# TensorE makes products that nobody reads, ahead of attention and in each turn of it

## The chip, the cores and the metric

The kernel runs on one core of one Trainium2 chip. The metric is device microseconds of one launch; smaller is better. Engines are named as the profile names them: PE (TensorE, with PEld for its weight loads), DVE (VectorE), ACT (ScalarE), POOL (GpSimd), SP (SyncE, which here only issues DMAs).

## The reference

The input is 32 x 256 tokens of 128 channels (8192 tokens). Three residual steps follow one another: half a mixture-of-experts feed-forward network (FFN), attention, and the same FFN again. Each starts with a layer norm.

```python
x = x + 0.5 * ffn(layernorm(x))
x = x + attn(layernorm(x))
x = x + 0.5 * ffn(layernorm(x))
```

In the FFN each token goes to one of 8 experts, the one with the largest of 8 gate logits; an expert is two dense layers (128 to 512, relu, 512 to 128) with biases. Attention has 16 heads of 8 channels. Within a segment of 256 tokens a head sees only every fourth token, and heads of the same residue modulo 4 (a class) see the same ones: 64 queries against 64 keys, softmax, and the context is added to the tokens that the class sees.

## The kernel before, in words

The order of the work is written out by hand, engine by engine: each engine has its own function, and semaphores tie the engines together. Engines execute their instructions in order.

*FFN.* VectorE normalizes and picks an expert for each token; PE counts ranks of tokens within an expert (`rank`, L1007, L1010, products of bfloat16 operands with a matrix of ones, `ones`, and a triangle, `tri`). POOL scatters the rows of x into HBM, sorted by expert (`sorted_rows`, L439, an indirect DMA of 128 rows each, 16 such DMAs for a group of 16 tiles). Then `experts(f, ...)` goes through 71 tiles of 128 sorted rows: SP loads rows and the expert's weights, PE transposes the rows (L1021) and multiplies with w1 (`hidden`, L1031) and w2 (`output`, L1042), ACT does relu (L476), DVE adds the residual (L786), POOL scatters the result back (L447). f is 0 for the first FFN and 1 for the second.

*Attention.* After the first FFN, SP waits until its last scatter has landed and loads x again (`x_sb`, L407), in 16 chunks of 4 tiles. Attention then runs in turns, `for j in STEPS: attention_step(j)` with j from -3 to 17; the 16 chunks are worked on in a pipeline over the turns. In turn j PE's order is:

- projections of q, k, v for chunk j+2 (L1080), into `bank[1]`, once ACT has taken the q and k blocks of the chunk before (`q_ready`, `k_ready`)
- gate logits of the second FFN for chunk j-2 (L997), and in turns 7, 11 and 15 the ranks of a group of tokens (L1007)
- scores of chunk j+1 (L1101), when q and k of it are ready
- transposes of x for chunk j+3 (L977)
- transposes of the probabilities of chunk j (L1115), two groups of four, into `bank[6]` and `bank[7]`
- transpose of the attended chunk j-1 (L1126)
- transposes of q and k of chunk j+2 (L1132), when DVE has added their bias (`qk_ready`)
- context of chunk j (L1143), group by group as ACT has copied the transposed probabilities (`probsT_copied`)

ACT scales the projections (L497), copies x transposed (L468), copies the transposed probabilities (`probsT`, L507, one copy for each group), then q (L511) and k, spread by head (L513), and does exp (L523). DVE takes the row maximum (L856) and subtracts it (L858), adds biases to q and k (L867) and v (L884), and divides the context by its sum (L825, L827), adds it to x (L835) and takes moments (L586) for the second FFN. A group of 16 tiles of the second FFN is complete after every fourth chunk; three turns later DVE places its rows (L681 to L691), and POOL starts its 16 scatters.

The wait that sets the place of the transposes of q and k, and the two waits of the context products:

```python
if 0 <= j + 2 < CHUNKS:
    pe.wait_ge(qk_ready, j + 3)
...
if 0 <= j < CHUNKS:
    pe.wait_ge(v_ready, j + 1)
    for s in range(2):
        pe.wait_ge(probsT_copied, 2 * j + s + 1)
```

Of the kernel before, what the change touches and what calls it, by code (L numbers as in the profile page):

```python
# [16 lines left out]
P = 128  # L17
# [35 lines left out]
def macaron_kernel(nc, x, w_qkv, b_qkv, gate_w, gate_b, w1, b1, w2, b2, consts, out):  # L53
# [4 lines left out]
    CHUNKS = TOKENS // (P * R)  # L58
# [13 lines left out]
    WORK = TILES + E - 1  # L72
# [61 lines left out]
    for f in range(2):  # L134
# [3 lines left out]
        ahead = (0, 14)[f]  # L138
        pool_order += early + outs[:ahead] + final + outs[ahead:]
    pool_no = {item: q for q, item in enumerate(pool_order)}  # L140

    RANK_TILE = 12
# [23 lines left out]
    with ExitStack() as ctx:  # L167
# [6 lines left out]
        bank = [ctx.enter_context(nc.psum_tensor(f"bank{i}", [P, 512], F32)) for i in range(2)]  # L174
# [13 lines left out]
        tri = sb("tri", [P, P], BF16)  # L188
        ones = sb("ones", [P, P], BF16)
# [109 lines left out]
        x_staged, xT_done, xT_copied = sem("x_staged"), sem("xT_done"), sem("xT_copied")  # L299
# [7 lines left out]
        probsT_done, probsT_copied = sem("probsT_done"), sem("probsT_copied")  # L307
# [659 lines left out]
        def _(pe):  # L967
# [46 lines left out]
            def experts(f, chores):  # L1014

                def transpose_x(i):
                    n = number(f, i)
                    pe.wait_ge(x_staged, n + 1)
                    if n >= 2:
                        pe.wait_ge(xT_copied, n - 1)  # L1020
                    nc.tensor.transpose(bank[6 + n % 2][:, 0:P], x_stage[:, n % DEEP, :], ident).then_inc(xT_done, 1)  # L1021

                def hidden(i):
                    n = number(f, i)
                    w = n % WEIGHT_SLOTS
                    pe.wait_ge(w_staged[w], 16 * (n // WEIGHT_SLOTS + 1))
                    pe.wait_ge(xT_copied, n + 1)
                    if n >= HIDDEN:
                        pe.wait_ge(relu_done, n + 1 - HIDDEN)
                    for c in range(HC):  # L1030
                        last = nc.tensor.matmul(bank[n % HIDDEN][:, c * P:(c + 1) * P],  # L1031
                                                stage_w[:, w, c * P:(c + 1) * P], xT[:, n % DEEP, :], start=True,
                                                stop=True)
                    last.then_inc(h_done, 1)

                def output(i):
                    n = number(f, i)
                    if n >= 2:
                        pe.wait_ge(y_summed, n - 1)
                    pe.wait_ge(relu_done, n + 1)  # L1040
                    for c in range(HC):
                        last = nc.tensor.matmul(bank[4 + n % 2][:, 0:D], hT[:, n % HIDDEN, c, :],  # L1042
                                                w2_sb[:, bass.ds(expert[i], 1), c, :], start=(c == 0), stop=(c == HC - 1))
                    last.then_inc(y_done, 1)

                listed = {spans[k][0]: list_no[k] for k in spans if k[0] == f}
                expert = {}

                def load_experts(i):
                    if i in listed:  # L1050
                        pe.wait_ge(tabled, listed[i] + 1)
                    for j, value in enumerate(load4(pe, ENGINE.PE, expert_of[f], i, E - 1)):
                        expert[i + j] = value

                for i in range(AHEAD):
                    transpose_x(i)
                for i in range(WORK):
                    hidden(i)
                    if i + AHEAD < WORK:
                        transpose_x(i + AHEAD)  # L1060
                    if i >= AHEAD:
                        output(i - AHEAD)
                    if i % QUAD == 0:
                        load_experts(i)
                    if i in chores:
                        chores[i]()
                for i in range(WORK - AHEAD, WORK):
                    output(i)

            def attention_step(j):  # L1070

                if 0 <= j + 2 < CHUNKS:
                    n = j + 2
                    m = stream_no["attn", n]
                    pe.wait_ge(xc_copied, m + 1)
                    if n >= 1:
                        pe.wait_ge(q_ready, n)
                        pe.wait_ge(k_ready, n)
                    for r in range(R):
                        last = nc.tensor.matmul(bank[1][:, r * QKVG:(r + 1) * QKVG], xc_T[:, m % 2, r, :],  # L1080
                                                wqkv_c[:, r, :], start=True, stop=True)
                    last.then_inc(qkv_done, 1)

                if 0 <= j - 2:
                    pe.wait_ge(shifted, 2 * min(j + 1, CHUNKS))
                    gate_attended(j - 2)
                for g in range(LAST):
                    if j == sum(groups[1, g]) + 3:
                        rank((1, g))

                if 0 <= j + 1 < CHUNKS:
                    n = j + 1
                    pe.wait_ge(q_ready, n + 1)
                    pe.wait_ge(k_ready, n + 1)
                    if n >= 1:
                        pe.wait_ge(shifted, 2 * n)
                    for r in range(R):
                        rows_r = slice(r * CLASS_CH, (r + 1) * CLASS_CH)
                        for b in range(2):
                            s = slice(b * SEQ, (b + 1) * SEQ)  # L1100
                            last = nc.tensor.matmul(classes[s, r, 0:CLASS_HEADS * SEQ], q_T[rows_r, s],  # L1101
                                                    k_by_head[rows_r, :, s], start=True, stop=True)
                    last.then_inc(scores_done, 1)

                if j + 3 < CHUNKS:
                    transpose_chunk("attn", j + 3)

                if 0 <= j < CHUNKS:
                    if j >= 1:
                        pe.wait_ge(ctx_used, j)  # L1110
                    for s in range(2):
                        pe.wait_ge(exp_done, 2 * j + s + 1)
                        for u in range(4):
                            r, w = 2 * s + u // 2, u % 2
                            last = nc.tensor.transpose(bank[6 + s][:, u * P:(u + 1) * P],  # L1115
                                                       probs[:, j % 2, r, w * P:(w + 1) * P], ident)
                        last.then_inc(probsT_done, 1)

                if 0 <= j - 1 < CHUNKS:

                    c = j - 1
                    pe.wait_ge(ctx_used, c + 1)
                    pe.wait_ge(xc_copied, CHUNKS + min(CHUNKS, j + 4))
                    if c >= 1:
                        pe.wait_ge(att_T_copied, c)
                    nc.tensor.transpose(bank[0][:, 0:P], attended[:, c % 2].rearrange("p h d -> p (h d)"),  # L1126
                                        ident).then_inc(att_T_done, 1)

                if 0 <= j + 2 < CHUNKS:
                    pe.wait_ge(qk_ready, j + 3)  # L1130
                    for s in range(2):
                        last = nc.tensor.transpose(bank[1][:, s * P:(s + 1) * P],  # L1132
                                                   qk[:, s, :, :].rearrange("p r n -> p (r n)"), ident)
                    last.then_inc(qkT_done, 1)
# [5 lines that stand above are left out]
                        for u in range(4 * s, 4 * s + 4):  # L1140
                            for b in range(2):
                                q = slice(b * SEQ, (b + 1) * SEQ)
                                last = nc.tensor.matmul(bank[6][q, u * PAIR:(u + 1) * PAIR], probsT[:, u, q],  # L1143
                                                        v_pairs[:, j % V_SLOTS, u // ROWS, u % ROWS, b, :],
                                                        start=True, stop=True)
                    last.then_inc(ctx_done, 1)
# [6 lines left out]
                             stop=True).then_inc(means_done, 1)  # L1153
# [12 lines left out]
            rank((0, 3))  # L1166
            pe.wait_ge(w2_loaded, 16)
            experts(0, {})
            pe.wait_ge(centred, 3)
            pe.wait_ge(blocks_cleared, 2 + 2 * V_SLOTS)  # L1170
            for j in STEPS:
# [43 lines left out]
```

## Time and profile before

| | us |
|---|---|
| median of 3 runs | 640.47 |
| lowest and highest run | 640.43 and 644.39 |
| the profiled execution | 640.94 |
| its span, from the first to the last instruction | 639.1 |
| first FFN and what is ahead of it | 0 to 273 |
| attention | 282.7 to 449 |
| second FFN, from its first transpose (partly beside scatters) | 449.7 to 639 |

The page says that PE is busy for 72% of the span, DVE for 50%, ACT for 43%, POOL for 42%. A share of the whole span says little here, since the three parts have different limits: attention is read by itself.
### The profile page before, as it was taken

Reading aid. Unit: us, or ns where it says so; the run is one execution under the profiler, and the core shown is the slowest. Engines: PE = TensorE matmul, PEld = TensorE weight load, DVE = VectorE, ACT = ScalarE, POOL = GpSimd, SP = SyncE. Lnnn points to the kernel's source line nnn. Section 1 sums busy time; section 2 is a strip of 40 time slices with the busy share of each in tenths; the row PEclk is TensorE's granted clock in tenths of the full one; section 3 lists DMA queues with packets and bytes.
Section 4 is the critical chain, followed back from the end, with each engine's and each line's share of the span. In section 5 each row is a group of like instructions: output and inputs, shape, how many; then the busy total and the mean of one; then the engine's idle time right before and its main releaser. Section 6 shows DMA issues by size and latency. Waiting matters only on the chain.

```text
span 639.1 us, 13269 instructions
## 1 busy us (share of the span) xinstructions
PE 458.9 (72%) x3914; PEld 424.6 (66%) x3914; DVE 317.5 (50%) x1229; ACT 273.3 (43%) x862; POOL 266.3 (42%) x288
## 2 busy tenths in 40 slices
PE   2971505089996999937788578548589429969995
PEld 2971504089996999925677436436589429969995
DVE  2640651056663664515799537836266125435552
ACT  1310100055653564616798626514155126535662
POOL 1166277634553445430000530632734754525554
PEclk9555555589998999966797857755679859979998
DMA  9923312156764876246000100322246426558750
GB/s 242 356 61 134 105 57 73 52 180 219 267 248 136 294 240 211 99 133 153 2 3 2 40 32 1 124 67 72 77 160 238 137 88 226 194 166 286 240 206 23
DMA packets 73189, 90.22 MB, mean 141 GB/s; under 512 B 11517, under 2 KB 49666, under 8 KB 72992
## 3 DMA queue, kind: packets, MB, share of 16 engines
q1 hardware_dynamic: 63760, 71.24, 33.5%
q0 software_dynamic: 8640, 17.52, 8.4%
q10 hardware_dynamic: 720, 0.60, 0.4%
q8 instruction: 35, 0.57, 0.4%
q14 instruction: 34, 0.28, 0.1%
HBM read 23.82 MB, written 19.62 MB: 68 GB/s over the span
## 4 chain that ended last, share of the span: by engine, by line
PE 56%; DVE 12%; issue 12%; another core or an unknown queue 9%; DMA 3%; ACT 3%; SPq 3%; POOL 1%; ACTq 0%; POOLq 0%; DVEq 0%
PE classes L1042 19%; PE bank L1031 14%; PE classes L1031 6%; PE classes L987 3%; PE bank L1021 3%; PE bank L977 2%; PE bank L1080 2%; DVE row_max L856 2%; DVE probs L858 2%; PE classes L1101 1%; DVE stats_sb L586 1%; ACT k_by_head L513 1%; PE bank L1143 1%; DMA bqkv_sb<-in_b_qkv 1%
## 5 line engine op out<-in xcount | busy, mean ns | idle before, releaser
L439 POOL DMA_INDIRECT sorted_rows<-x_sb,rows x128 | 123.7, 967 | 203.0 <-DVE rows L691 161.2
L476 ACT ACTIVATE hT<-bank,stage_w 128x128 f32<-128x128 f32 x380 | 108.4, 372 | 130.6 <-PE bank L1031 71.6
L1042 PE MATMUL classes<-w_sb,hT 128*128 x1136 | 157.8, 284 | 7.0 <-issue 6.5
L1042 PEld LDWEIGHTS classes<-w_sb,hT 128*128 128x128 f32 x1136 | 145.5, 201 | 8.5 <-issue 8.5
L1031 PE MATMUL bank<-xT,stage_w 128*128 128x128 f32 x760 | 108.4, 289 | 38.0 <-issue 36.8
L1031 PEld LDWEIGHTS bank<-xT,stage_w 128*128 128x128 f32 x760 | 99.4, 204 | 40.5 <-issue 40.3
L770 DVE COPY xT<-bank 128x128 f32<-128x128 f32 x142 | 41.0, 290 | 140.8 <-PE bank L1021 70.3
L447 POOL DMA_INDIRECT x<-y_rows,tile_rows x71 | 69.9, 984 | 82.8 <-DVE y_rows L794 36.4
L447 POOL DMA_INDIRECT out_x<-y_rows,tile_rows x71 | 70.1, 987 | 82.1 <-DVE y_rows L786 54.2
L476 ACT ACTIVATE hT<-classes,stage_w 128x128 f32<-128x128 f32 x188 | 53.8, 370 | 84.1 <-PE classes L1031 36.1
L1031 PE MATMUL classes<-xT,stage_w 128*128 128x128 f32 x376 | 53.5, 288 | 8.6 <-issue 8.6
L786 DVE SCALAR_TENSOR_TENSOR y_rows<-classes,residual 128x128 f32<-128x128 f32 x142 | 41.2, 290 | 36.6 <-PE classes L1042 16.4
L1021 PE MATMUL bank<-cst,x_stage 128*128 128x128 f32 x142 | 41.3, 293 | 22.7 <-DVE x_stage L763 20.6
L763 DVE TENSOR_SCALAR x_stage<-tile_rows 128x128 f32<-128x128 f32 x142 | 48.4, 347 | 16.9 <-DMA tile_rows<-sorted_rows 15.9
L1031 PEld LDWEIGHTS classes<-xT,stage_w 128*128 128x128 f32 x376 | 49.1, 204 | 9.5 <-issue 9.5
L468 ACT ACTIVATE xc_T<-bank 128x512 f32<-128x512 f32 x32 | 19.0, 600 | 65.4 <-PE bank L977 38.9
L1080 PE MATMUL bank<-wqkv_c,xc_T 128*128 128x104 f32 x128 | 26.5, 347 | 22.6 <-issue 14.7
L987 PEld LDWEIGHTS classes<-gate_c,xc_T 128*128 128x128 f32 x128 | 27.0, 312 | 20.8 <-issue 11.7
L778 DVE SCALAR_TENSOR_TENSOR residual<-stage_w,tile_rows 128x128 f32<-128x128 f32 x142 | 40.5, 285 | 0.2
L987 PE MATMUL classes<-gate_c,xc_T 128*128 128x8 f32 x128 | 26.1, 334 | 19.6 <-ACT xc_T L468 10.0
L1080 PEld LDWEIGHTS bank<-wqkv_c,xc_T 128*128 128x128 f32 x128 | 22.3, 250 | 25.6 <-issue 24.4
L1021 PEld LDWEIGHTS bank<-cst,x_stage 128*128 128x128 f32 x142 | 21.6, 152 | 23.0 <-issue 12.7
(114 smaller groups left out, 522.4 us busy)
## 6 DMA issues: line engine op xcount, KB each, us to landing
stage_w<-w_pack SPq DMA_DIRECT2D x142, 322.0 KB
tile_rows<-sorted_rows SPq DMA_DIRECT2D x142, 68.0 KB
x_sb<-x SPq DMA_DIRECT2D x16, 268.0 KB, 5.2
x_sb<-in_x SPq DMA_DIRECT2D x16, 256.0 KB, 5.4
w_pack<-in_w SPq DMA_DIRECT2D x1, 2048.0 KB
w_sb<-in_w SPq DMA_DIRECT2D x1, 2048.0 KB, 12.6
sorted_rows<-x_sb,rows POOLq DMA_INDIRECT x128
sorted_rows<-filler SPq DMA_DIRECT2D x17, 68.0 KB
```

The costliest lines, as they stand in the source:

```text
L439: pool.indirect_dma_start(out=sorted_rows, out_offset=bass.IndirectOffsetOnAxis(ap=rows[k][:, t:t + 1], axis=0), in_=x_sb[:, groups[k][0] ...
L447: pool.indirect_dma_start(out=(x1, out)[f], out_offset=bass.IndirectOffsetOnAxis(ap=tile_no[:, s, :], axis=0), in_=y_rows[:, s, 0:(OUT_W, ...
L476: last = nc.scalar.activation(hT[:, n % HIDDEN, c, :], bank[n % HIDDEN][:, c * P:(c + 1) * P], ACT.Relu, bias=stage_w[:, n % WEIGHT_SLOTS, ...
L763: nc.vector.tensor_scalar(x_stage[:, n % DEEP, :], tile_rows[:, s, 0:D], tile_rows[:, s, C_MEAN:C_MEAN + 1], tile_rows[:, s, C_RSTD:C_RSTD ...
L770: nc.vector.tensor_copy(xT[:, n % DEEP, :], bank[6 + n % 2][:, 0:P]).then_inc(xT_copied, 1)
L778: nc.vector.scalar_tensor_tensor(out=residual[:, n % 3, :], in0=stage_w[:, w, HID + HC:PACK], scalar=0.5, in1=tile_rows[:, s, 0:D], op0=AL ...
L786: nc.vector.scalar_tensor_tensor(out=y_rows[:, s, 0:D], in0=bank[4 + n % 2][:, 0:D], scalar=0.5, in1=residual[:, n % 3, :], op0=ALU.mult, ...
L987: last = nc.tensor.matmul(logits_bank(k)[:, t * E:(t + 1) * E], xc_T[:, n % 2, r, :], gate_c[:], start=True, stop=True)
L1021: nc.tensor.transpose(bank[6 + n % 2][:, 0:P], x_stage[:, n % DEEP, :], ident).then_inc(xT_done, 1)
L1031: last = nc.tensor.matmul(bank[n % HIDDEN][:, c * P:(c + 1) * P], stage_w[:, w, c * P:(c + 1) * P], xT[:, n % DEEP, :], start=True, stop=True)
L1042: last = nc.tensor.matmul(bank[4 + n % 2][:, 0:D], hT[:, n % HIDDEN, c, :], w2_sb[:, bass.ds(expert[i], 1), c, :], start=(c == 0), stop=(c ...
L1080: last = nc.tensor.matmul(bank[1][:, r * QKVG:(r + 1) * QKVG], xc_T[:, m % 2, r, :], wqkv_c[:, r, :], start=True, stop=True)
```

## The change

The new function `keep_busy(n)` issues n products of 512 columns on PE: the weights are `ones`, the moving operand is `tri` four times over, both bfloat16, and the result goes to `bank[7]`, where nothing reads it. It is called in two places: 40 products after the last tile of the first FFN, ahead of attention, and 3 products in each of the turns 0 to 15, between the transpose of the attended chunk and the transposes of q and k. In the second place PE first waits until ACT has copied both groups of transposed probabilities, since the second one lies in `bank[7]`.

```diff
+    START_WARMERS, WARMERS = 40, 3
...
+            def keep_busy(n):
+
+                for _ in range(n):
+                    nc.tensor.matmul(bank[7][:, 0:512], ones[:], tri[:].unsqueeze(1).to_broadcast([P, 512 // P, P]),
+                                     start=True, stop=True, skip_group_check=True)
...
                     nc.tensor.transpose(bank[0][:, 0:P], attended[:, c % 2].rearrange("p h d -> p (h d)"),
                                         ident).then_inc(att_T_done, 1)
+
+                if 0 <= j < CHUNKS:
+                    pe.wait_ge(probsT_copied, 2 * j + 2)
+                    keep_busy(WARMERS)
 
                 if 0 <= j + 2 < CHUNKS:
                     pe.wait_ge(qk_ready, j + 3)
...
             experts(0, {})
+            pe.wait_ge(xT_copied, WORK)
+            keep_busy(START_WARMERS)
             pe.wait_ge(centred, 3)
```

PE's order between the first FFN and attention, before: the last product of the FFN (with w_sb) and the first transposes of attention (of x_sb); `cst` holds the identity.

```order
L1042 MATMUL classes<-w_sb,hT 128x128
L977 MATMUL bank<-cst,x_sb 128x128 [waits x_loaded0,xc_copied,blocks_cleared,centred]
L977 MATMUL bank<-cst,x_sb 128x128 x3
L1080 MATMUL bank<-wqkv_c,xc_T 128x104 [waits xc_copied]
L1080 MATMUL bank<-wqkv_c,xc_T 128x104 x3
```

The same place in the changed program, whose line numbers are 3 higher up to L1069 and 9 to 15 higher behind it:

```order
L1045 MATMUL classes<-w_sb,hT 128x128
L1076 MATMUL bank<-tri,ones 128x512 [waits xT_copied]
L1076 MATMUL bank<-tri,ones 128x512 x39
L980 MATMUL bank<-cst,x_sb 128x128 [waits x_loaded0,xc_copied,blocks_cleared,centred]
L980 MATMUL bank<-cst,x_sb 128x128 x3
L1089 MATMUL bank<-wqkv_c,xc_T 128x104 [waits xc_copied]
L1089 MATMUL bank<-wqkv_c,xc_T 128x104 x3
```

Forty rows have come in between; they wait for a semaphore of the FFN and not for x.

PE's order in turn 3, before: the end of the turn, from the transposes of the probabilities on.

```order
L1115 MATMUL bank<-cst,probs 128x128 [waits exp_done,ctx_used]
L1115 MATMUL bank<-cst,probs 128x128 x3
L1115 MATMUL bank<-cst,probs 128x128 [waits exp_done]
L1115 MATMUL bank<-cst,probs 128x128 x3
L1126 MATMUL bank<-cst,attended 128x128 [waits att_T_copied,xc_copied,ctx_used]
L1132 MATMUL bank<-cst,qk 128x128 [waits qk_ready]
L1132 MATMUL bank<-cst,qk 128x128
L1143 MATMUL bank<-v_pairs,probsT 64x18 [waits probsT_copied,v_ready]
L1143 MATMUL bank<-v_pairs,probsT 64x18 x7
L1143 MATMUL bank<-v_pairs,probsT 64x18 [waits probsT_copied]
L1143 MATMUL bank<-v_pairs,probsT 64x18 x7
```

The same place in the changed program:

```order
L1124 MATMUL bank<-cst,probs 128x128 [waits exp_done]
L1124 MATMUL bank<-cst,probs 128x128 x3
L1135 MATMUL bank<-cst,attended 128x128 [waits att_T_copied,xc_copied,ctx_used]
L1076 MATMUL bank<-tri,ones 128x512 [waits probsT_copied]
L1076 MATMUL bank<-tri,ones 128x512 x2
L1145 MATMUL bank<-cst,qk 128x128 [waits qk_ready]
L1145 MATMUL bank<-cst,qk 128x128
L1156 MATMUL bank<-v_pairs,probsT 64x18 [waits probsT_copied,v_ready]
L1156 MATMUL bank<-v_pairs,probsT 64x18 x7
L1156 MATMUL bank<-v_pairs,probsT 64x18 [waits probsT_copied]
L1156 MATMUL bank<-v_pairs,probsT 64x18 x7
```

The wait for the copied probabilities now stands ahead of the transposes of q and k too, and no longer only ahead of the context products. Nothing else moves on PE, and no row of the other engines differs.

## Rows read from the trace of the kernel before

**Rows 1.** The page's part 2: the granted clock in 40 slices of the span.
```profile
PEclk9555555589998999966797857755679859979998
```

**Rows 2.** Windows: busy us (instructions) of PE, PEld, DVE, ACT, POOL; clock, DMA, GB/s.
```profile
282.70:355.30 72.60, 58.04 (x662) 46.52 (x665) 54.32 (x170) 56.29 (x161) 0.00 (x0) 0.80 0.21 56
355.30:378.00 22.70, 12.84 (x86) 6.85 (x87) 5.97 (x20) 6.89 (x18) 15.41 (x16) 0.66 0.14 49
378.00:402.50 24.50, 20.83 (x234) 16.76 (x241) 20.19 (x65) 17.18 (x50) 0.00 (x0) 0.76 0.01 1
402.50:425.60 23.10, 8.02 (x71) 6.57 (x71) 10.01 (x37) 6.87 (x18) 15.50 (x16) 0.60 0.30 107
425.60:442.50 16.90, 15.49 (x150) 12.46 (x149) 15.11 (x48) 9.34 (x22) 0.00 (x0) 0.50 0.29 90
```

**Rows 3.** Timeline, the end of the first stall: start, us, what, [idle before, released by].
```profile
378.05 0.26 DVE L825 RECIPROCAL inv_sum<-bank 128x16 f32<-128x16 f32 x1 [15.94 <-remote]
```

**Rows 4.** Timeline, turns 3 and 4, PE and ACT.
```profile
323.80 1.08 ACT L507 ACTIVATE probsT<-bank 128x512 f32<-128x512 f32 x2
...
324.59 0.44 PE L1132 MATMUL bank<-cst,qk 128*128 128x128 f32 x2 [0.29 <-DVE qk L867]
...
325.24 1.14 ACT L513 ACTIVATE k_by_head<-bank,cst 128x128 f32<-128x128 f32 x4
...
326.52 1.11 PE L1080 MATMUL bank<-wqkv_c,xc_T 128*128 128x104 f32 x8 [0.45 <-ACT k_by_head L513]
...
327.72 0.69 PE L1101 MATMUL classes<-k_by_head,q_T 32*64 32x256 f32 x16
...
330.32 0.44 PE L1132 MATMUL bank<-cst,qk 128*128 128x128 f32 x2 [0.29 <-DVE qk L867]
```

**Rows 5.** Groups by form, 348.4 to 349.4 us, ranking products: busy us, mean ns.
```profile
L1007 PE MATMUL classes<-onehot,ones 128*128 128x120 bf16 x1 | 0.2, 213 | 0.0
...
L1007 PE MATMUL classes<-onehot,ones 128*128 128x8 bf16 x1 | 0.2, 166 | 0.0
```

**Rows 6.** Timeline, the opening of attention on PE.
```profile
282.74 1.08 PE L977 MATMUL bank<-cst,x_sb 128*128 128x128 f32 x4 [9.60 <-DMA x_sb<-x]
...
290.53 2.01 PE L1080 MATMUL bank<-wqkv_c,xc_T 128*128 128x104 f32 x8 [1.49 <-ACT k_by_head L513]
...
292.47 1.16 PE L1101 MATMUL classes<-k_by_head,q_T 32*64 32x256 f32 x16
```

**Rows 7.** Windows: where the clock falls and where it is low.
```profile
277.00:278.00 1.00, 0.00 (x0) 0.00 (x0) 0.00 (x0) 0.00 (x0) 0.81 (x1) 0.64 0.02 1
294.00:298.00 4.00, 1.54 (x10) 1.03 (x9) 3.53 (x9) 2.56 (x7) 0.00 (x0) 0.93 0.46 119
...
312.00:318.00 6.00, 6.00 (x54) 5.14 (x53) 4.10 (x15) 4.78 (x13) 0.00 (x0) 0.50 0.00 0
...
339.00:345.00 6.00, 5.71 (x37) 4.92 (x38) 5.57 (x20) 4.73 (x12) 0.00 (x0) 0.50 0.01 3
390.00:396.00 6.00, 5.66 (x60) 5.29 (x61) 4.08 (x14) 3.64 (x13) 0.00 (x0) 0.50 0.01 3
```

**Rows 8.** Timeline, turns 1 and 2: the copies and the transposes of q and k.
```profile
308.92 1.12 ACT L507 ACTIVATE probsT<-bank 128x512 f32<-128x512 f32 x2
...
310.89 0.44 PE L1132 MATMUL bank<-cst,qk 128*128 128x128 f32 x2 [1.38 <-DVE qk L867]
...
318.36 1.08 ACT L507 ACTIVATE probsT<-bank 128x512 f32<-128x512 f32 x2 [0.26 <-PE bank L1115]
...
318.72 0.38 PE L1132 MATMUL bank<-cst,qk 128*128 128x128 f32 x2
```

**Rows 9.** Timeline, turn 14, ahead of the third scatter run.
```profile
435.09 1.97 PE L1115 MATMUL bank<-cst,probs 128*128 128x128 f32 x8 [1.03 <-DVE attended L827]
...
437.10 0.60 ACT L507 ACTIVATE probsT<-bank 128x512 f32<-128x512 f32 x1 [0.26 <-PE bank L1115]
437.20 1.90 PE L1143 MATMUL bank<-v_pairs,probsT 128*64 128x18 f32 x32
```

## The prediction

> **What bounds the kernel now.** I read the clock row of the page first, since the added work can act only through TensorE: the granted clock is 0.5 or near 1.0, and in the middle of the span, where attention stands, it goes back and forth [rows 1]. Then I cut attention into stretches with the busy-time view [rows 2]. From 282.7 to 355.3 us it runs at a mean clock of 0.80 with POOL idle. From 355.3 to 378.0 and from 402.5 to 425.6 POOL issues 16 scatters each, and there PE is busy only 12.84 of 22.70 and 8.02 of 23.10 us. In these two stretches everything else comes nearly to rest: the first VectorE instruction after the first one waited 15.94 us for nothing that the profile names [rows 3]. So a scatter run has a length of its own, some 23 us, and what the change gains or loses inside it is lost to the run. Three stretches remain where a turn of attention sets the pace: 282.7 to 355.3 (A), 378.0 to 402.5 (B), and 425.6 to 442.5 (C, clock 0.50, PE busy 15.49 of 16.90 us) [rows 2].
>
> Last I read one turn at full clock in the timeline [rows 4]. ScalarE's copies of the transposed probabilities (L507) run from 323.80 for 1.08 us. PE's transposes of q and k (L1132) start at 324.59, before the copies are over; ScalarE then makes the k blocks (L513, end 326.38), and 0.14 us later PE starts the next projection (L1080, 1.11 us) and the scores (L1101, 0.69 us). The next L1132 starts at 330.32, so a turn takes 5.73 us, and L1132 to L513 to L1080 to L1101 stands in its cycle. The reader is to see that what delays L1132 by a microsecond delays the turn by about as much.
>
> **The change part by part.** Only PE's order differs; the other four engines' rows are the same.
>
> *Price of one product.* Shown with bfloat16 operands are the products that rank tokens: at full clock 120 columns take 213 ns and 8 columns 166 ns [rows 5], so a column costs 47/112 = 0.42 ns and 512 columns 0.215 us in a row of such products. That is 0.64 us for three, and twice that, 1.28 us, at clock 0.5 (estimates). Bounds: not under the 0.14 us per float32 pass of L1080 (1.11 us for 8) [rows 4], and not over the product's whole length taken without overlap, 166 + 504 x 0.42 = 378 ns.
>
> The Trainium skill (TensorE: Matmul & The Clock Gate, section "Back-to-back issue gap") puts a sustained stream of weight load and 512-column product pairs at about 131 ns each, well under what the slope per column gives here. By that figure 40 products would take 5.2 us and three 0.39 us, and the sum below would fall by some 2 us. The trace's slope is at odds with it, and I go by the trace.
>
> *The 40 products.* PE's last product of the first FFN ends 9.60 us before its first transpose of attention at 282.74 [rows 6]. 40 x 0.215 = 8.6 us fits in the gap, and only at the upper price of 0.378 us (15.1 us) would attention start 5.5 us late. I cost them at nothing; the cover is the wait for x_sb. What they can give: without them the clock falls between 277 and 278 us [rows 7] and attention opens at 0.5. On its chain stand a projection of 2.01 us and scores of 1.16 us [rows 6] that take 1.11 and 0.69 at full clock [rows 4]: 0.90 + 0.47, with half of the 1.08 us of L977 some 1.9 us. But the opening is sparse: from 294 to 298 us PE was busy 1.54 of 4 us and the clock fell again [rows 7]. Between 0 and 1.9 I take 0.6, nearer to nothing.
>
> *Three in each turn: what they cost.* They wait for both copies (L507) and stand ahead of L1132. So L1132 can start at the end of the copies + 0.14 + 0.64 us. The 0.14 is the gap after L513 [rows 4]. Queued behind them: L1132, the context products (L1143), the next L1080 and L1101; ScalarE waits for L1132, VectorE for L1143 and L1101.
> - Turn 3: 323.80 + 1.08 + 0.78 = 325.66 against 324.59: 1.1 us [rows 4]. Turn 4 repeats it.
> - Turn 1: 308.92 + 1.12 + 0.78 = 310.82 against 310.89, where L1132 waited for VectorE anyway: nothing. Turn 2: 318.36 + 1.08 + 0.78 = 320.22 against 318.72: 1.5 us [rows 8].
> - Turns 0, 5 and 6 I take like turn 3. Turn 7 ends in the scatter run. Stretch A: 1.5 + 5 x 1.1 = 7.0 us, between 0 (if ScalarE's queue hid them) and 7 x 1.5 = 10.5.
> - Stretch B: turn 9 costs 1.1, turn 10 is taken like turn 1: +1.1.
> - Stretch C: at clock 0.5 the context products of turn 14 move from 437.20 to 437.10 + 0.60 + 0.14 + 1.28 = 439.12, 1.9 us later [rows 9]; these stand before the ranking that starts the next scatters.
>
> *What they give.* A cold stretch of 6 us holds one projection and one scores group: 1.4 us, and up to 1.9 with L977; I take 1.7. In A the cold stretches 312 to 318 and 339 to 345 begin right after turn 1 and turn 5 [rows 7], that is where the new products stand, so both may go: -3.4. The one at 390 to 396 in B I take at half: -0.85. In C, at full clock, the products cost 0.64 instead of 1.28, and L1115 (1.97) and L1143 (1.90) [rows 9] would fall by nearly half, of which I count 1.7: the sum there is -0.5; cold it is +1.9. I take the middle, +0.7.
>
> *Sum.* A: 7.0 - 0.6 - 3.4 = +3.0. B: 1.1 - 0.85 = +0.25. C: +0.7. Together +4.0 us. The profiled execution took 640.94 us (span 639.1 and 1.84 around it), 0.47 over the median of 640.47; so 644.9 for such an execution and 644.5 for the median.
>
> **Rivals.**
> 1. *The clock stays up through all of attention.* For it: the new products come exactly into the gaps. Then A is 7.0 - 1.9 - 3 x 1.7 (the cold stretch behind the fall by 298 us too) = 0, B 1.1 - 1.7 = -0.6, C -0.5: -1.1 us, 639.4, not slower than before. It takes over once three products keep the clock up in the idle after L1132, and its end is further down if ScalarE hides part of the 1.1 us: with 0.5 us a turn instead, A falls by 3.6 and the time is 635.8. Against it: turns -2 and -1 have no products.
> 2. *The clock goes as before.* For it: PE was busy throughout 312 to 318 and for 15.49 of 16.90 us in C, and in both the clock stayed at 0.5 [rows 2, 7]. Then A +7.0, B +1.1, C +1.9: +10.0 us, 650.5.
> 3. *The scatter runs change.* The two stalls are 12 to 16 us long and their cause is not in the rows. If one less instruction fell into them, or PE's later instructions came to other places, one stall could go or a further one appear: 628 or 652.
>
> The Trainium skill (same page, section "What's actually happening") advises to count the ramp of the clock at under 1% of a typical span, which speaks against much gain from any such change. The cold stretches counted here (1.9, three of 1.7 in A, one in B, 2.4 in C) come to some 11 us, 1.7% of 639.1, so here the trace gives it more room, but it is a ceiling that the cost of the products has to be taken from.
>
> **How the numbers follow.** My forecast (641 to 648) has 0.45, of which a quarter lies over 1%; rival 1 has 0.25 (a fifth of it faster by over 1%); rival 2 has 0.2, all slower by over 1%; rival 3 has 0.1, more of it fast than slow. 1%, 6.4 us, is about what a measurement of this kernel can tell from no change. Faster by over 1%: 0.12; within: 0.55; slower: 0.33. The range 634 to 652 takes in rivals 1 and 2 and leaves out the far ends of rival 3; the forecast's own is 641 to 648.
>
> **What would show it.** In the timeline after: the 40 products end before x_sb lands and the first transpose is not late; in a turn at full clock L1132 starts some 0.8 us after the second copy's end and the turn takes 6.8 instead of 5.73 us; the cold stretches after turns 1 and 5 are gone; the first scatter run starts about 3 us later. Wrong would make it: turns near 5.7 us in spite of the products (they are hidden), a clock that stays at 0.5 in the same places, or a scatter run whose stall is gone.

## The result, and the profile after

The changed kernel took 649.07 us (median of 26 runs, 637.15 to 660.41) against 640.45 us before (26 runs, 630.36 to 644.58). The ratio is 1.0116, 95% interval 1.0065 to 1.0168: slower, by some 1%. (Ratios use only the runs near the fastest of their kernel, which leaves out most of after's, so they are not quotients of the medians, here 1.0135; the profiled execution of the wait-only kernel below lies outside too, and only single operations are read from it.) The profiled execution took 645.92 us, span 644.1, which is 5.0 over before's span of 639.1. The other 3.6 us between the medians are not in this profile.

I compare stretches by the first transpose of attention and the first scatter of each run. With A as in the prediction, and B and C from scatter run to scatter run, stalls included, before has 72.59, 47.17 and 40.07 us, after 76.81, 45.56 and 43.80. Attention starts 1.24 us earlier, and all that follows the third run's start is 0.1 us shorter. The difference is thus A and C: +4.22 and +3.73, with B at -1.61.

The page's part 2 of after, the granted clock, beside [rows 1]:
```profile
PEclk9999997579998999987997859655679859979999
```
Busy time in windows of after: the stretches of [rows 2] (us of PE, PEld, DVE, ACT, POOL with counts; clock, DMA share, GB/s).
```profile
281.50:358.30 76.80, 57.78 (x668) 43.53 (x668) 54.42 (x170) 55.02 (x159) 0.00 (x0) 0.89 0.20 52
358.30:380.50 22.20, 10.15 (x84) 7.94 (x85) 5.95 (x20) 8.14 (x21) 15.42 (x16) 0.64 0.15 51
380.50:403.87 23.37, 19.04 (x243) 14.79 (x244) 20.18 (x65) 16.58 (x49) 0.01 (x1) 0.90 0.01 1
403.87:426.80 22.93, 8.51 (x74) 5.97 (x72) 10.01 (x37) 6.12 (x18) 15.46 (x16) 0.61 0.30 107
426.80:447.67 20.87, 19.81 (x162) 14.82 (x162) 15.11 (x48) 10.65 (x25) 0.00 (x0) 0.50 0.25 74
```
The clock did rise in A, from 0.80 to 0.89, and in B from 0.76 to 0.90. A is longer all the same. C stays at 0.50. The windows that [rows 7] shows cold (clock 0.50), and a new cold one at 348:
```profile
312.00:318.00 6.00, 4.32 (x43) 3.22 (x44) 5.63 (x18) 5.24 (x13) 0.00 (x0) 1.00 0.01 3
339.00:345.00 6.00, 4.84 (x74) 3.89 (x72) 5.57 (x20) 5.49 (x16) 0.00 (x0) 1.00 0.01 3
348.00:354.00 6.00, 5.83 (x55) 4.98 (x54) 2.67 (x10) 2.66 (x11) 0.00 (x0) 0.50 0.02 4
390.00:396.00 6.00, 4.20 (x67) 3.00 (x51) 5.72 (x18) 4.87 (x17) 0.00 (x0) 1.00 0.00 0
```
From 301 to 347 the records show the full clock throughout, where before fell twice. Timeline of after on PE, the opening ([rows 6] before) and turns 3 and 4 ([rows 4]; L1145, L1156, L1089 and L1110 are before's L1132, L1143, L1080 and L1101):
```profile
271.79 8.80 PE L1076 MATMUL bank<-tri,ones 128*128 128x512 bf16 x40
281.50 0.63 PE L980 MATMUL bank<-cst,x_sb 128*128 128x128 f32 x4 [0.92 <-DMA x_sb<-x]
...
288.84 2.00 PE L1089 MATMUL bank<-wqkv_c,xc_T 128*128 128x104 f32 x8 [1.49 <-ACT k_by_head L516]
...
324.66 0.38 PE L1145 MATMUL bank<-cst,qk 128*128 128x128 f32 x2
...
327.73 0.69 PE L1110 MATMUL classes<-k_by_head,q_T 32*64 32x256 f32 x16
...
330.68 0.82 PE L1076 MATMUL bank<-tri,ones 128*128 128x512 bf16 x3 [0.63 <-ACT probsT L510]
331.33 0.38 PE L1145 MATMUL bank<-cst,qk 128*128 128x128 f32 x2
```
The 40 products end 0.92 us before x_sb lands, so the first transpose is not late; the second projection of the opening still takes 2.00 us, its length at 0.50. In the turn, PE stands still 0.63 us for the copies (L510), makes the three products in 0.65 us, and the turn is 331.33 - 324.66 = 6.67 us long against 5.73. Both the idle time and the products stand ahead of L1145 in the turn's cycle.

The end of the second scatter run and the turns behind it, timeline of after on PE ([rows 9] shows turn 14 of before); then DVE at the end of both stalls ([rows 3]):
```profile
425.39 0.19 PE L1156 MATMUL bank<-v_pairs,probsT 128*64 128x18 f32 x1 [2.52 <-issue]
426.79 2.02 PE L1089 MATMUL bank<-wqkv_c,xc_T 128*128 128x104 f32 x8 [1.21 <-issue]
428.61 0.51 PE L1000 MATMUL classes<-gate_by_class,att_T 128*128 128x32 f32 x2
429.05 1.16 PE L1110 MATMUL classes<-k_by_head,q_T 32*64 32x256 f32 x16
...
432.80 1.46 PE L1076 MATMUL bank<-tri,ones 128*128 128x512 bf16 x3 [0.48 <-ACT probsT L510]
434.05 0.63 PE L1145 MATMUL bank<-cst,qk 128*128 128x128 f32 x2
434.62 1.90 PE L1156 MATMUL bank<-v_pairs,probsT 128*64 128x18 f32 x32
...
440.91 1.46 PE L1076 MATMUL bank<-tri,ones 128*128 128x512 bf16 x3 [0.47 <-ACT probsT L510]
442.30 1.90 PE L1156 MATMUL bank<-v_pairs,probsT 128*64 128x18 f32 x32
```
```profile
381.15 0.26 DVE L828 RECIPROCAL inv_sum<-bank 128x16 f32<-128x16 f32 x1 [14.57 <-remote]
...
427.11 0.26 DVE L828 RECIPROCAL inv_sum<-bank 128x16 f32<-128x16 f32 x1 [12.40 <-remote]
```
Both runs are as long as before, 358.31 to 381.15 and 403.87 to 427.11 or 22.84 and 23.24 us (before 22.72 and 23.20). But in the second stall of before PE had made the next projections when VectorE's first instruction ended the stall at 425.70, and the scores start 0.54 us behind that; here nearly all of the projections come behind it, and the scores 1.94 us behind. The same place in the timeline of before on PE:
```profile
425.45 0.55 PE L1080 MATMUL bank<-wqkv_c,xc_T 128*128 128x104 f32 x2 [1.76 <-issue]
425.79 0.52 PE L997 MATMUL classes<-gate_by_class,att_T 128*128 128x32 f32 x2
426.24 1.16 PE L1101 MATMUL classes<-k_by_head,q_T 32*64 32x256 f32 x16
```
How the work got behind the stall shows at the start of the run. The ranking that starts the scatters stands ahead of the products in turn 11, and the transposes of q and k stand behind them. Timeline of PE and POOL, before and then after:
```profile
399.27 0.44 PE L1132 MATMUL bank<-cst,qk 128*128 128x128 f32 x2 [0.58 <-ACT probsT L507]
...
402.50 0.96 POOL L439 DMA_INDIRECT sorted_rows<-x_sb,rows  x1 [27.20 <-DVE rows L691]
...
410.41 0.69 PE L1132 MATMUL bank<-cst,qk 128*128 128x128 f32 x2 [0.70 <-issue]
```
```profile
401.36 0.38 PE L1145 MATMUL bank<-cst,qk 128*128 128x128 f32 x2
...
403.87 0.96 POOL L442 DMA_INDIRECT sorted_rows<-x_sb,rows  x1 [25.21 <-DVE rows L694]
...
415.20 0.64 PE L1145 MATMUL bank<-cst,qk 128*128 128x128 f32 x2
```
Before, these transposes start 3.23 us ahead of the run and the next ones 7.91 us into it; after, 2.51 us ahead and 11.33 us into it. In all profiles of this document without products of 512 columns ahead of them, the one with the bare wait too, it is 3.14 to 3.23 and 7.90 to 7.99 us, in all five with them 1.69 to 2.51 and 9.64 to 24.94 us.

### The profile page after: what moved, and what is told of

Read it like the earlier page. It is cut to its first block, busy times and chain, and to the rows that moved or that the text cites. A ratio compares the mean times of both kernels' runs of the same rounds, so it can differ in the third digit from the quotient of the medians.

```text
span 644.1 us, 13445 instructions
## 1 busy us (share of the span) xinstructions
PE 468.6 (73%) x4002; PEld 426.8 (66%) x4002; DVE 318.0 (49%) x1229; ACT 272.4 (42%) x862; POOL 266.2 (41%) x288
## 3 DMA queue, kind: packets, MB, share of 16 engines
q1 hardware_dynamic: 63760, 71.24, 33.2%
## 4 chain that ended last, share of the span: by engine, by line
PE 59%; issue 15%; ACT 9%; another core or an unknown queue 5%; DVE 5%; DMA 3%; SPq 2%; POOL 1%; ACTq 0%; POOLq 0%; DVEq 0%
PE classes L1045 19%; PE bank L1034 13%; PE classes L1034 7%; PE classes L990 3%; PE bank L1024 3%; PE bank L1076 2%; PE bank L1089 2%; PE bank L980 2%; ACT k_by_head L516 2%; PE bank L1124 2%; ACT probsT L510 2%; PE bank L1156 2%; PE classes L1110 1%; SPq L387 1%
## 5 line engine op out<-in xcount | busy, mean ns | idle before, releaser
L990 PEld LDWEIGHTS classes<-gate_c,xc_T 128*128 128x128 f32 x128 | 28.9, 332 | 18.0 <-issue 11.9
L990 PE MATMUL classes<-gate_c,xc_T 128*128 128x8 f32 x128 | 28.2, 351 | 16.0 <-issue 8.9
L1076 PE MATMUL bank<-tri,ones 128*128 128x512 bf16 x88 | 25.1, 422 | 15.2 <-ACT probsT L510 8.4
L1089 PE MATMUL bank<-wqkv_c,xc_T 128*128 128x104 f32 x128 | 22.5, 319 | 15.6 <-ACT k_by_head L516 7.6
```

Of the source, the lines that this page charges most:

```text
L990: last = nc.tensor.matmul(logits_bank(k)[:, t * E:(t + 1) * E], xc_T[:, n % 2, r, :], gate_c[:], start=True, stop=True)
L1076: nc.tensor.matmul(bank[7][:, 0:512], ones[:], tri[:].unsqueeze(1).to_broadcast([P, 512 // P, P]), start=True, stop=True, skip_group_check ...
```

## The experiments

Each ratio is to the kernel before on the same chip. "A" is the first transpose of attention to the first scatter run, "C after the stall" the second run's stall end to the third run, both in us and from the profiled execution; A of before is 72.59, and 73.71 in the control, so about 1 us of A is wander. The line of the transposes of q and k (L1132 in before, L1145 in after) has another number in some of these kernels: L1144, L1141 or L1151.

| run | median, us (before) | ratio (95%) | A | clock in A | C after the stall |
|---|---|---|---|---|---|
| before | 640.45 | | 72.59 | 0.80 | 16.87 |
| after | 649.07 (640.45) | 1.0116 (1.0065 to 1.0168) | 76.81 | 0.89 | 20.56 |
| e1_start_only | 645.25 (644.84) | 1.0074 (1.0032 to 1.0116) | 73.41 | 0.79 | 17.13 |
| e2_turns_only | 651.29 (644.84) | 1.0149 (1.0059 to 1.024) | 78.59 | 0.81 | 21.91 |
| e3_wait_only | 647.94 (644.84) | 1.0063 (0.9996 to 1.0131) | | | |
| e4_behind_context | 650.12 (644.84) | 1.0144 (1.0082 to 1.0206) | 74.22 | 0.84 | 18.53 |
| f0_before_again | 640.54 (640.21) | 0.9974 (0.9941 to 1.0008) | 73.71 | 0.77 | 16.88 |
| f1_six | 653.77 (640.21) | 1.0221 (1.0184 to 1.0259) | 81.56 | 0.90 | 20.50 |
| f2_not_in_last_turns | 648.87 (640.21) | 1.012 (1.007 to 1.0169) | 78.15 | 0.85 | 19.47 |
| f3_opening_and_behind_context | 639.4 (640.21) | 1.0019 (0.9981 to 1.0057) | 73.70 | 0.88 | 16.88 |
| g0_after_again | 655.52 (644.9) | 1.0189 (1.0136 to 1.0242) | 77.34 | 0.87 | 19.30 |
| g1_short_no_copy_wait | 643.96 (644.9) | 0.9948 (0.9902 to 0.9995) | 72.51 | 0.87 | 17.15 |
| g2_short_and_opening | 641.14 (644.9) | 0.9937 (0.9894 to 0.9979) | 71.24 | 0.90 | 17.13 |
| h0_short_and_opening_again | 642.5 (642.72) | 0.9976 (0.9938 to 1.0015) | 70.37 | 0.93 | 16.94 |

**The two halves apart.** First the 40 products alone:
```diff
-                if 0 <= j < CHUNKS:
-                    pe.wait_ge(probsT_copied, 2 * j + 2)
-                    keep_busy(WARMERS)
```

> Only the 40 products ahead of attention; none in the turns, and no wait there. Delay theory (what costs is that the transposes of q and k start later in each turn): 0 to 2 us faster than before, ratio 0.997 to 1.000; the first scatter run starts 71.5 to 72.6 us after the first transpose of attention (72.6 in before, 76.8 in the changed kernel). Start theory (the 40 products cost the time, by code or by the load of x beside them): slower than before by 5 us or more.

Then the three in each turn alone:
```diff
-            pe.wait_ge(xT_copied, WORK)
-            keep_busy(START_WARMERS)
```

> Only the three products in each turn, with their wait; none ahead of attention. Delay theory: as the changed kernel, 4 to 9 us slower than before, ratio 1.006 to 1.014; a turn at full clock takes 6.7 us (5.73 before). Start theory: as before within 2 us.

The turns alone do what the whole change does (A 78.59, turns 3 and 4 at 6.67 and 6.68 us), and the start alone leaves the turns of before (5.80 and 5.73) and A within the wander (73.41; 71.5 to 72.6 were expected). What the 40 give is 0.45 us by the first L1145, 288.51 - 283.35 = 5.16 us behind the first transpose against 5.61 in before, and nothing of it is left in A. Whether they cost something is not settled: the ratio of 1.0074 has an interval above 1, but the medians differ by only 0.4 us, and the runs of before on this chip spread from 635.09 to 649.86. The longer turns come from the products in the turns and their wait.

**The wait without the products.**
```diff
                 if 0 <= j < CHUNKS:
                     pe.wait_ge(probsT_copied, 2 * j + 2)
-                    keep_busy(WARMERS)
...
-            pe.wait_ge(xT_copied, WORK)
-            keep_busy(START_WARMERS)
```

> No products at all; only the wait for both copies ahead of the transposes of q and k. Delay theory: the transposes start at the end of the copies, 0.35 us later than before at full clock, so 6 turns x 0.35 = 2 us by the first scatter run and 2 to 3 us in all; the clock falls in the same places as before. Theory that PE's own time counts (products lengthen a turn wherever they stand): no difference from before.

Timeline on PE, the transposes behind the bare wait in two turns:
```profile
324.29 0.44 PE L1144 MATMUL bank<-cst,qk 128*128 128x128 f32 x2 [0.63 <-ACT probsT L510]
...
332.88 0.58 PE L1144 MATMUL bank<-cst,qk 128*128 128x128 f32 x2 [0.47 <-ACT probsT L510]
```
The wait alone leaves PE idle for 0.63 us and delays the transposes; this turn then took 8.59 us, with scores of 1.16 us, their length at the low clock, and the next, nearly all at full clock, 6.22, which is 0.49 over before. So about half of the 0.94 us may be the wait; that is one turn of one profile. Its 0.6% and the 1.5% of wait and products have intervals that overlap, so how the cost divides between the two is not settled by these totals.

**Twice the products.**
```diff
-    START_WARMERS, WARMERS = 40, 3
+    START_WARMERS, WARMERS = 40, 6
```

> Six products in each turn instead of three, at the place of the change. Delay theory: the transposes of q and k come 0.65 us later still, a turn at full clock takes 7.3 us (6.7 with three), the first scatter run comes 3.5 to 4 us later than with three (80 to 81 us after the first transpose), and the whole is 6 to 9 us slower than the changed kernel, ratio to before 1.018 to 1.028. Rival, that most of the cost is the wait and the products pay for themselves by the clock: within 2 us of the changed kernel.

Timeline on PE, turn 4; the turn before had L1145 at 330.62:
```profile
336.63 1.47 PE L1076 MATMUL bank<-tri,ones 128*128 128x512 bf16 x6 [0.63 <-ACT probsT L510]
337.94 0.38 PE L1145 MATMUL bank<-cst,qk 128*128 128x128 f32 x2
```
The turn is 7.32 us, 0.65 over that with three: as much as the first three take (331.33 - 330.68). A grew by 4.75 more at a clock that hardly differs (0.90 against 0.89), and the kernel is 13.6 us over before on its chip, where the change was 8.6 and, a second time, 10.6 us over on theirs. That is what a delay on the chain does; products that pay for themselves through the clock would not do it.

**The products behind the context products**, where the copies are waited for anyway, so that L1145's counterpart is not held back:
```diff
-                if 0 <= j < CHUNKS:
-                    pe.wait_ge(probsT_copied, 2 * j + 2)
-                    keep_busy(WARMERS)
...
                     last.then_inc(ctx_done, 1)
+                    keep_busy(WARMERS)
```

> 40 products ahead of attention as in the changed kernel; the three of a turn stand behind the context products at the end of the turn, with no wait ahead of the transposes of q and k. Delay theory: the transposes are not late; at full clock the products end some 0.2 us after the k blocks are ready, so a turn takes 5.9 to 6.0 us; with the clock kept up the first scatter run starts 69 to 71 us after the first transpose of attention, and the whole is 2 to 5 us faster than before, ratio 0.992 to 0.997. Theory that PE's own time counts: a turn of 6.4 us or more, and slower than before by 4 us or more.

Timeline on PE, two turns:
```profile
332.63 0.44 PE L1141 MATMUL bank<-cst,qk 128*128 128x128 f32 x2 [0.29 <-DVE qk L870]
...
334.04 0.82 PE L1076 MATMUL bank<-tri,ones 128*128 128x512 bf16 x3
...
338.43 0.44 PE L1141 MATMUL bank<-cst,qk 128*128 128x128 f32 x2 [0.29 <-DVE qk L870]
```
The turn fell to 5.80 us, as the delay theory says, but A only to 74.22, not to the 69 to 71 expected. The kernel was slower than before and not faster, and its total of 1.0144 is not explained by the stretches after the start of attention, which together are 1 us longer than before: in this profile the first FFN, which no edit touches, ended 8 us later than before and attention started at 290.82. The miss has a cause that I did not find. The next run takes the same place, but only up to turn 11, and adds six products ahead of the opening projections:
```diff
+                    if j < 0:
+                        keep_busy(2 * WARMERS)
...
                     last.then_inc(ctx_done, 1)
+                    if j < 12:
+                        keep_busy(WARMERS)
```

> 40 products ahead of attention; six behind the transposes of q and k in the opening turns -2 and -1, where TensorE waits 1.5 us for the k blocks; three behind the context products in turns 0 to 11, with no wait ahead of the transposes; none later. Delay theory with the clock kept up from the start: the opening projections take 1.1 instead of 2.0 us, turns at full clock 5.8 us, the first scatter run comes 68 to 70 us after the first transpose of attention, the second 45 us behind it, and the whole is 4 to 7 us faster than before, ratio 0.989 to 0.995. Theory that products cost wherever they stand: slower than before by 3 us or more.

A was 73.70 (68 to 70 were expected), that of its control 73.71, and the total the same as before, though the clock in A was 0.88 against 0.77. The turn behind the opening shrank to 5.76 us (before 6.68, control 7.41), but turn 7 took 8.31 (6.65 and 6.80) and turn 2 8.53 (7.83 and 7.96): what was won at one end was lost at the other.

**Without the last turns.**
```diff
-                if 0 <= j < CHUNKS:
+                if 0 <= j < 12:
```

> As the changed kernel, without the products and their wait in turns 12 to 15. If the last turns cost what the two profiles show, the distance from the second to the third scatter run goes back from 43.8 to 40 us and the whole is 3 to 4 us faster than the changed kernel, ratio to before 1.005 to 1.009. Rival, that this distance is the clock's or the stall's: it stays near 43.8.

C after the stall did not return to 16.9; it is 19.47, and the ratio stayed above the 1.005 to 1.009 expected. Timeline of this run, DVE at the stall's end and PE behind it:
```profile
428.41 0.26 DVE L828 RECIPROCAL inv_sum<-bank 128x16 f32<-128x16 f32 x1 [12.46 <-PE bank L1156]
```
```profile
429.45 2.00 PE L1089 MATMUL bank<-wqkv_c,xc_T 128*128 128x104 f32 x8 [1.08 <-ACT k_by_head L516]
431.25 0.51 PE L1000 MATMUL classes<-gate_by_class,att_T 128*128 128x32 f32 x2
431.69 1.16 PE L1110 MATMUL classes<-k_by_head,q_T 32*64 32x256 f32 x16
```
Scores start 3.28 us behind the stall's end, against 0.54 in before; the rest is 16.19 against 16.33. So with no product in the turns of C its excess is all work that PE carried out of the stall. In the table the five profiles with three or six products of 512 columns ahead of L1145, at least up to turn 11, have 19.3 to 21.9 us here, those without them 16.9 to 17.2 (18.5 with products behind the context in every turn).

**The two kernels again, as controls.**

> The kernel before, unchanged, as a control: a ratio of 1.000 with an interval of half a per cent, and a second profile of it. Delay theory: the distances between scatter runs come out as in the first profile within 1.5 us each (72.6, 47.2, 40.1 us). Rival, that the distances wander by themselves from run to run as much as the change moved them: they differ by 3 us or more.

> The changed kernel again, for a second profile and beside the next two on one chip. If the first profile stands for it: first scatter run 76 to 79 us after the first transpose of attention, third run 43 to 45 us after the second (40.1 in both profiles of before), 5 to 9 us slower than before. Rival, that these distances depend on the phase of the clock alone: they scatter by more than 2 us about those of the first profile.

Before against itself gives 0.9974 with an interval that holds 1, and its A, turns 3 and 4 (5.84 and 5.73) and C repeat. After again has turns of 6.68 and 6.68 and A at 77.34: what the prediction rests on repeats. The kernel was 10.6 us slower, more than the 5 to 9 expected. Its profile, with a span of 656.1 us, also holds a second scatter run of 27.5 us, in which ScalarE waited 12.18 us and then 5.74 more, the only such run in these profiles; C is 46.76 us there, against 43.80 in the first profile and 40.07 in before.

**Products that hold nothing back.** Eight products of 96 columns into the free end of bank 1, behind the wait until ScalarE has scaled the projections (qkv_scaled, which VectorE's qk, the next L1145's own wait, needs as well) and not behind the copies, up to turn 11; no 40 at the start:
```diff
-                if 0 <= j < CHUNKS:
-                    pe.wait_ge(probsT_copied, 2 * j + 2)
-                    keep_busy(WARMERS)
+                if 0 <= j < 12:
+                    pe.wait_ge(qkv_scaled, j + 3)
+                    keep_busy_short(8)
```

> Eight products of 96 columns in turns 0 to 11, at the place of the change but into free columns of bank 1, so that they wait only for the scaled projections and not for the copies; none ahead of attention. They take 8 x 96 x 0.42 ns = 0.32 us, of which 0.29 us fits in the wait for VectorE ahead of the transposes. Delay theory: a turn at full clock takes 5.7 to 5.8 us; if they also keep the clock up, the first scatter run comes 68 to 71 us after the first transpose and the whole is 2 to 5 us faster than before; if not, within 1.5 us of before. Rival, that unread products cost in themselves: 4 us or more slower.

The same with the 40 at the start and six products of 512 columns ahead of the two opening projections:
```diff
+                    if j < 0:
+                        keep_busy(2 * WARMERS)
```

> The same eight short products in turns 0 to 11, with the 40 products ahead of attention and six behind the transposes of q and k in the opening turns. Delay theory: the turn from -1 to 0 takes 5.8 us as in the kernel with the opening products (6.7 to 7.4 in before), later turns as in the kernel with short products alone: first scatter run 67 to 70 us after the first transpose, 3 to 6 us faster than before, ratio 0.990 to 0.996. If the whole does not follow the distances: within 2 us of before.

> The kernel with eight short products in turns 0 to 11, six in the opening turns and the 40 ahead of attention, a second time. If it is faster than before for the reason given: ratio 0.990 to 0.998 again, first scatter run 71 to 72 us after the first transpose of attention and the second 45.1 us behind it (73 and 47.2 in before). Rival, that the first ratio was chance: 0.998 to 1.003, or distances as in before.

Timeline on PE of the first of these, turns 3 and 4; then of the second, the opening:
```profile
328.42 0.50 PE L1082 MATMUL bank<-tri,ones 128*128 128x96 bf16 x8
328.87 0.44 PE L1151 MATMUL bank<-cst,qk 128*128 128x128 f32 x2
...
334.61 0.44 PE L1151 MATMUL bank<-cst,qk 128*128 128x128 f32 x2
```
```profile
290.71 2.57 PE L1076 MATMUL bank<-tri,ones 128*128 128x512 bf16 x6
293.11 1.03 PE L1095 MATMUL bank<-wqkv_c,xc_T 128*128 128x104 f32 x8
```
In the first kernel the turn stays at 5.74 us with eight extra products in it, but A is 72.51, no clear gain (68 to 71 were expected). In the second the opening projection takes 1.03 instead of 2.00, the turn behind the opening 5.76 and 5.78 us, against 6.68 and 7.41, and A is the shortest of all, 71.24 and 70.37, at clocks of 0.90 and 0.93. So with the opening the added work may be worth some 2 us in A where nothing waits for it; at the same clock of 0.90, six products in the way made A 81.56. The Trainium skill (TensorE: Matmul & The Clock Gate, "What's actually happening") puts the clock's ramp at under 1% of a typical span. The 2 of 639 us won back here lie under that, but no run shows what the clock costs in all. In the total the gain is not settled: 0.9937 the first time, 0.9976 with an interval that holds 1 the second. No run shows a version clearly faster than before.

## Why the prediction came out as it did

The sign and the mechanism in the turn were as predicted, and the time lies in the range, though over the forecast's own 641 to 648. The band that got most of the chance, within 1%, holds the lower part of the measured interval and not its middle. One term, C, came out five times as large, and turn 7, put at nothing, gave +1.83 us. That the sum of the stretches was not further off was luck: B, 1.9 us below its forecast, took part of it back, and did not do so in the second profile.

| step | predicted, us | measured, us |
|---|---|---|
| three products, full clock / cold | 0.64 / 1.28 | 0.65 / 1.25 |
| 40 products | no delay, gain 0.6 | no delay; first L1145 0.44 nearer to the start (alone 0.45, but nothing in A) |
| turn 0 | +1.1 | +1.39 |
| turn 1 | 0 | -0.20 |
| turn 2 with the cold stretch gone | 1.5 - 1.7 | -0.24 |
| turns 3, 4, 5 | +1.1 each | +0.81, +0.94, +0.70 |
| turn 6 with the cold stretch gone | 1.1 - 1.7 | -0.56 |
| turn 7 and the way to the scatters | 0 | +3.25 - 1.42 |
| A | +3.0 | +4.22 |
| B | +0.25 | -1.61 |
| C | +0.7 | +3.73 |

(Turn k is the distance between the transposes of q and k of turns k-1 and k; three products cold: 434.05 - 432.80.)

1. *Price of a product.* Right. The 40 took 8.80 us, 0.22 each, and six instead of three added 0.65 us. The Trainium skill (TensorE: Matmul & The Clock Gate, "Back-to-back issue gap") gives about 131 ns as sustained and about 216 ns as isolated spacing for 512 columns. This trace's 220 ns agrees with the second, though the 40 follow each other without a gap; the sum by the first would have been some 2 us lower, further from the measured time.
2. *The delay of L1132.* Right, and the runs show it: without products of 512 columns or the wait ahead of it turn 4 is 5.73 to 5.80 us, with three 6.67 to 6.68, with six 7.32. The size was a little high, 0.70 to 0.94 us in turns 3 to 5 for 1.1 each.
3. *What the clock gives back.* Where the forecast put it, its size was right: turns 2 and 6 lost their cold stretches and came out at -0.24 and -0.56 for -0.2 and -0.6. But turn 7 was costed at nothing, and a stretch at 0.50 began there that before does not have (348 to 354 in the windows above). That turn is 3.25 us longer, of which 1.42 do not reach the scatters (transposes of turn 7 to the first scatter: 355.33 - 352.10 before, 358.31 - 356.50 after). In the second profile of after such a stretch, at 0.50 from 348 to 352, falls into turn 6, which takes 9.35 (8.09 before): the place moves, and why is not shown.
4. *Rival 1*, the clock up through all of attention, came true in part (1.00 from 301 to 347), and A was still not at its 0: the opening gave 0.44 of the 1.9, the cold stretch behind the fall at 298 did not go but came earlier (0.50 from 297 to 299 in after), and turn 7 lost instead. In B the cold stretch went whole, where I counted half; there B came out at -1.61, but at +0.97 in the second profile of after, so that gain is luck.
5. *C, the step that failed.* The prediction took the middle between warm and cold, +0.7, and held that what the change gains or loses inside a scatter run is lost to the run. (The warm end adds up to -0.4 and not -0.5, which leaves the middle near +0.7.) The run's length did hold. But the products put L1145 nearer to the first scatter, and PE left work undone in the run: 1.40 us later scores behind the stall. Then turn 13, which the sum left out, 1.31 (its context products start 434.62 - 429.05 = 5.57 us behind the scores, before 4.26), and turn 14 0.98 of the cold 1.9 that the bound gave; together 3.69. The clock stayed at 0.50, as rival 2 had it for this stretch.

What stays open: the 3.6 us of the medians that the profile of after does not hold (a longer second scatter run, as in its second profile, would be one candidate, not shown); why the kernel with products behind the context products is slower; why the unchanged start of the kernel ends anywhere from 279.45 to 290.82 us in these profiles; why the clock falls in the turns where it does; and what holds the engines still in the scatter runs.

## What to carry to other kernels

Work that is only there to hold the clock should stand where the engine waits anyway, and be over when that wait ends. Here it cost about 1 us in each turn at full clock where it brought a new wait onto the chain, and nothing there where it fitted ahead of a wait that the chain had; no version was clearly faster even so. Price it as a delay of whatever is queued behind it, and set against that only the operations that stand on the chain in a cold stretch. The scatter runs, of nearly fixed length, did not swallow the delay that came before them: look at which work is still done inside such a stretch.

## What the runs showed that I had not expected

The scatter runs keep their length whatever stands around them: from the first scatter's start to VectorE's first instruction behind the stall the first run took 22.7 to 23.0 us and the second 23.1 to 23.4, in all profiles but the one of 27.5, while the turns between the first two runs took 22.1 to 25.2. The clock can rise by a tenth over 70 us (0.77 to 0.88 in the run with products behind the context) without the stretch becoming shorter at all.
